# A two-layer network on one core: no meetings between stages, the next batch's norm inside the output projection, the causal mask added by TensorE

**Profiler page.** One profiled execution on the slowest core, in us unless ns is written; L12 is line 12 of the kernel. 1 busy time (PEld: TensorE's weight loads), 2 busy tenths in 40 slices (PEclk: granted clock), 3 DMA queues, 4 the chain that ended last, 5 costly groups with the idle time before them and its releaser, 6 DMA issues.

```text
span 2891.3 us, 42591 instructions
## 1 busy us (share of the span) xinstructions
PE 2705.3 (94%) x15406; PEld 2154.7 (75%) x15406; DVE 1977.0 (68%) x3046; ACT 1465.6 (51%) x2996; POOL 1412.5 (49%) x1020
## 2 busy tenths in 40 slices
PE   6899999999989899988978999999999898999888
PEld 4688888888878577657856888888888685776577
DVE  5799999999972441363467999999999624414534
ACT  5455556555545332373365555555555453324633
POOL 2366666666640233354423766666666403343543
PEclk9899999999999899999989999999999898999999
DMA  3344444444425223205523444444444252221064
GB/s 99 109 160 143 146 152 154 146 155 150 143 95 143 76 80 82 61 1 171 167 66 127 150 157 144 143 150 159 143 152 156 87 142 72 80 81 52 12 189 131
DMA packets 163504, 348.96 MB, mean 121 GB/s; under 512 B 19809, under 2 KB 21601, under 8 KB 162657
## 3 DMA queue, kind: packets, MB, share of 16 engines
q1 hardware_dynamic: 156096, 334.57, 36.5%
q10 hardware_dynamic: 7200, 11.68, 1.2%
HBM read 343.15 MB, written 3.01 MB: 120 GB/s over the span
## 4 chain that ended last, share of the span: by engine, by line
PE 77%; DVE 13%; ACT 4%; issue 2%; POOL 2%; DMA 1%; ACTq 0%; DVEq 0%; SPq 0%; POOLq 0%
PE ps L334 14%; PE ps L336 14%; PE ps L335 14%; PE ps L948 4%; PE ps L970 4%; PE ps L971 4%; PE ps L972 4%; PE ps L1347 3%; PE ps L936 3%; PE ps L1348 3%; PE ps L953 3%; PE ps L924 2%; DVE ps L1138 2%; DVE s_tok L1192 1%; POOL Pm L1960 1%
## 5 line engine op out<-in xcount | busy, mean ns | idle before, releaser
L413 POOL TENSOR_TENSOR w_lo<-raw,w_hi 128x512 fp32r<-128x512 f32 x576 | 843.2, 1472 | 750.9 <-ACT w_hi L406 750.6
L406 ACT ACTIVATE w_hi<-raw 128x512 fp32r<-128x512 f32 (+1 forms) x660 | 413.4, 628 | 556.8 <-PE ps L336 280.4
L334 PE MATMUL ps<-xl,w_hi 128*128 128x512 f32 x1472 | 602.9, 410 | 40.5 <-POOL w_lo L413 25.6
L335 PE MATMUL ps<-xh,w_lo 128*128 128x512 f32 x1472 | 582.5, 396 | 0.0
L336 PE MATMUL ps<-xh,w_hi 128*128 128x512 f32 x1472 | 582.5, 396 | 0.0
L1138 DVE TENSOR_TENSOR_SCAN ps<-eL,ident 128x512 f32<-128x512 f32 x256 | 460.7, 1800 | 0.5
L1051 ACT ACTIVATE Xd<-Xk,to_end 128x64 f32<-128x64 f32 x768 | 222.2, 338 | 355.2 <-DVE Xk L1130 355.2
L334 PEld LDWEIGHTS ps<-xl,w_hi 128*128 128x128 f32 x1472 | 282.5, 192 | 106.7 <-issue 36.7
L1250 POOL TENSOR_TENSOR yacc<-yacc,ysq 128x512 f32<-128x512 f32 x112 | 144.6, 1291 | 435.6 <-ACT ysq L1069 435.6
L336 PEld LDWEIGHTS ps<-xh,w_hi 128*128 128x128 f32 x1472 | 281.3, 191 | 60.8
L335 PEld LDWEIGHTS ps<-xh,w_lo 128*128 128x128 f32 x1472 | 282.8, 192 | 57.4 <-issue 3.4
(11 more groups left out here) (233 smaller groups left out, 4920.3 us busy)
## 6 DMA issues: line engine op xcount, KB each, us to landing
raw<-in_wf SPq DMA_DIRECT2D x576, 256.0 KB, 4.2
eL<-step_decay SPq DMA_DIRECT2D x128, 512.0 KB, 4.2
eC<-chunk_decay SPq DMA_DIRECT2D x128, 384.0 KB, 4.7
raw<-in_wi SPq DMA_DIRECT2D x168, 256.0 KB, 2.7
q_scale<-in_q_scales SPq DMA_DIRECT2D x84, 256.0 KB, 3.5
xt<-in_x ACTq DMA_DIRECT2D x3, 1024.0 KB, 7.9
fx<-in_x ACTq DMA_DIRECT2D x2, 1024.0 KB, 5.3
out_x<-xo ACTq DMA_DIRECT2D x8, 256.0 KB, 2.5
```

What stands on the lines that cost most here:

```text
L334: pe.matmul(out, hi, xlo, start=first, stop=False)
L335: pe.matmul(out, lo, xhi, start=False, stop=False)
L406: act.activation(m.w_hi[:, n % RING, :], src, ACT.Copy).then_inc(s.hi_ready, 1)
L413: pool.tensor_tensor(m.w_lo[:, n % RING, :], src, m.w_hi[:, n % RING, :].bitcast(F32), ALU.subtract).then_inc(s.lo_ready, 1)
```

**Starting point.**

- median of 3 runs: 2892.9 us
- the profiled execution's own time: 2893.07 us
- its span in the profile: 2891.3 us
- TensorE matmuls busy: 2705.3 us (94%)
- TensorE weight loads busy: 2154.7 us (75%)
- VectorE busy: 1977.0 us (68%)
- ScalarE busy: 1465.6 us (51%)
- GpSimd busy: 1412.5 us (49%)
- mean granted TensorE clock: 0.97
- TensorE's share of the chain that ended last: 77%

**Task.**

```python
xn = layernorm(x)
s = mamba2(xn)                    # 128 heads of 64, 8 groups, state 128, chunks of 128
g = silu(ffn(xn))                 # ternary weights, 512 -> 1792 -> 512, scales per row
x = x + s * g
xn = layernorm(x)
s = attention(xn)                 # qkv, two causal convolutions of 3 taps on q and k, mean terms,
                                  # l2 norm, rope, then 16 heads of 64 with 4 kv heads:
#     scores = einsum('bhqd,bhkd->bhqk', q, kg) * scale
#     scores = where(causal, scores, finfo.min)
#     out = einsum('bhqk,bhkd->bhqd', softmax(scores), vg); return out @ w_o.T
g = silu(ffn(xn))                 # int4 weights with a float scale per group of 128
x = x + s * g
```

**Modification.** The meetings are gone; the first norm of the second batch is moved into the first batch's attention stage: x is fetched amid the heads, the mean's products stand ahead of the output projection, the variance's in its middle, the normalising on VectorE follows, and the split into high and low parts stands at the end of the second feed-forward. The scales of the int4 tiles are fetched once q is final, and the first three tiles are scaled and rounded within the output projection. Two more changes: the causal mask is added to the scores by a product of an identity with the mask that accumulates in the same bank, and four more weight tiles are fetched ahead of the scan. Memory is laid out anew so that the buffers that now live at the same time don't overlap (not shown, nor is the removal of names that nothing uses any more). The programs of the four engines at the end call the pieces in the new order, with the first batch's norm ahead of the loop over the batches.

```diff
@@ names, banks and meetings
-N_MEET = 4
-(IN_LN0, AFTER_SCAN, IN_LN1, AFTER_ATT) = range(N_MEET)
...
-def meet(eng, s, b, k):
-    eng.drain().then_inc(s.met, 1)
-    eng.wait_ge(s.met, (b * N_MEET + k + 1) * 4)
-    eng.sem_inc(s.meeting_left, 1)
-LN_MEAN, LN_VAR = 0, 1
+LN_MEAN, LN_VAR = 2, 3
...
@@ the norm ahead of the first stage, split in pieces (all meet() calls in it are gone)
-def ln0_pe(pe, m, s, b):
+def mean0(pe, m, s, b):
     pe.wait_ge(s.x_loaded, (b + 1) * 16)
-    pe.wait_ge(s.ff_hh, b * 2 * MF + 1)
     for k in range(KX):
-        mm = pe.matmul(m.ps[:, LN_MEAN, :], m.mean_w[:, :], m.xt[:, k, :], start=k == 0, stop=k == KX - 1)
+        mm = pe.matmul(m.ps[:, LN_MEAN, :], m.mean_w[:, :], m.xn[:, k, :], start=k == 0, stop=k == KX - 1)
     mm.then_inc(s.ln_mm, 1)
+def variance0(pe, m, s, b):
     for k in range(KX):
         variance(pe, m, s, b, 0, k)
-    meet(pe, s, b, IN_LN0)
+def squares0(act, m, s, b):
     for k in range(KX):
         square(act, m, s, b, 0, k)
+def centre0(dve, m, s, b):
     dve.wait_ge(s.ln_mm, b * 4 + 1)
     for k in range(KX):
-        centre(dve, m, s, b, 0, m.xt, k)
+        centre(dve, m, s, b, 0, m.xn, k)
+def normalise0(dve, m, s, b):
     inverse_deviation(dve, m, s, b, 0)
+    dve.wait_ge(s.ln_rs, b * 2 + 1)
+    for k in range(KX):
+        dve.wait_ge(s.ln_sq, b * 2 * KX + (k + 1))
+        dve.tensor_tensor(m.xn[:, k, :], m.xn[:, k, :], m.rstd[:, :], ALU.mult).then_inc(s.ln_xn, 1)
@@ ln1_pe, ln1_act, ln1_dve
-    meet(pe, s, b, IN_LN1)
...
@@ loads
-FIRST = N_BC + 2
+FIRST = N_BC + RAW
...
-def bc_prepare(act, m, s):
+def bc_prepare(act, m, s, b):
+    act.dma_start(m.xn[:, :, :], m.A["x"][b]).then_inc(s.x_loaded, 16)
...
@@ bc_act
     for i in range(N_BC + 1):
+        if b and 1 <= i <= KX:
+            store(act, m, s, b - 1, i - 1)
+        if i == G:
+            act.wait_ge(s.stored, b * KX * 16 + 1)
...
@@ scan_loads
     def weights(o, n):
-        load_tile(sp, m, s, o.at, n, m.A["wf"][n])
+        if n >= FIRST:
+            load_tile(sp, m, s, o.at, n, m.A["wf"][n])
...
@@ ffn_pe
         if f >= 2:
             pe.wait_ge(s.ff_h, o.h + (f - 1))
+        elif kind == 1:
+            pe.wait_ge(s.s2_copied, b * KX + (f + 3))
+            if f == 1 and b + 1 < NB:
+                pe.wait_ge(s.ln_sd, (b + 1) * 2 + 1)
...
@@ ffn_act
-    if kind == 1:
-        load_x(act, m, number(act, NB - 1 - b), s.x_loaded, m.xt)
-        for k in range(RING):
-            make_hi(act, m, s, start.at, start.base + k)
...
     o = run_stages(act, b, kind, stage)
+    if kind == 1 and b + 1 < NB:
+        act.wait_ge(s.w_used, o.at.tiles + (o.base + N_FFN - 2 + RING))
+        nxt = At(act, b + 1)
+        for k in range(KX):
+            high_part(act, m, s, b + 1, 0, k)
+            if k < 2:
+                make_hi(act, m, s, nxt, k)
...
-    if kind == 1:
-        for k in range(KX):
-            act.wait_ge(s.fo_x, b * 2 * KX + KX + (k + 1))
-            act.dma_start(m.A["out"][bass.ds(b, 1), :, k, :].rearrange("o p t -> p (o t)"),
-                          m.xo[:, k, :]).then_inc(s.stored, 16)
+    if kind == 1 and b + 1 < NB:
+        make_hi(act, m, s, nxt, RING - 1)
+def store(act, m, s, b, k):
+    act.wait_ge(s.fo_x, b * 2 * KX + KX + (k + 1))
+    act.dma_start(m.A["out"][b, :, k, :], m.xo[:, k, :]).then_inc(s.stored, 16)
...
@@ ffn_dve
-    else:
-        for k in range(RING):
-            scale_tile(dve, m, s, start.at, start.base + k)
...
     run_stages(dve, b, kind, stage)
+    if kind == 1 and b + 1 < NB:
+        for k in range(KX):
+            low_part(dve, m, s, b + 1, 0, k)
@@ att_pe: scores, and the output projection
             mm = pe.matmul(m.ps[:, B_S + 2 * (n % 2) + r, 0:(i + 1) * P], m.qf[half, t, i * P:(i + 1) * P],
-                           m.kf[half, t // 4, 0:(i + 1) * P], start=True, stop=True)
+                           m.kf[half, t // 4, 0:(i + 1) * P], start=True, stop=False)
+        if n == 0:
+            pe.wait_ge(s.mask_ready, b + 1)
+        for r in range(2):
+            mm = pe.matmul(m.ps[:, B_S + 2 * (n % 2) + r, i * P:(i + 1) * P], m.ident_r[:, :], m.causal_r[:, :],
+                           start=False, stop=True)
         mm.then_inc(s.s_mm, 1)
...
+    if b + 1 < NB:
+        pe.wait_ge(s.p_ready, first + N_UNITS)
+        mean0(pe, m, s, b + 1)
     pe.wait_ge(s.o_lo, (b + 1) * MQ + 1)
     for mt in range(KX):
+        if mt == 2 and b + 1 < NB:
+            variance0(pe, m, s, b + 1)
@@ att_act
+    act.activation(m.causal_r[:, :], m.causal[:, :], ACT.Copy).then_inc(s.mask_ready, 1)
...
     for now, middle, late in in_units((0, 3, 5)):
+        if now == N_UNITS // 2 and b + 1 < NB:
+            act.wait_ge(s.ln_xl, (b + 1) * 3 * KX)
+            act.wait_ge(s.q_final, row + NF + 1)
+            bc_prepare(act, m, s, b + 1)
...
-            if 2 * mt + half + RING < N_WO:
+            if 2 * mt + half + RING < N_WO + RING:
                 make_hi(act, m, s, at, A_WO + 2 * mt + half + RING)
         act.wait_ge(s.w_used, at.tiles + (A_WO + 2 * mt + 2 + RING))
         act.activation(m.s2[:, mt, :], m.ps[:, mt % 2, :], ACT.Copy).then_inc(s.s2_copied, 1)
+        if mt == 0 and b + 1 < NB:
+            squares0(act, m, s, b + 1)
+        if mt == 2 and b + 1 < NB:
+            deviation(act, m, s, b + 1, 0)
@@ att_dve
-        diag = banks[:, :, i * P:(i + 1) * P]
-        dve.tensor_tensor(diag, diag, m.causal[:, :].unsqueeze(1).to_broadcast([P, 2, P]), ALU.add).then_inc(s.s_masked, 1)
-        dve.wait_ge(s.s_masked, first + (n + 1))
...
+    if b + 1 < NB:
+        centre0(dve, m, s, b + 1)
+    for k in range(RING):
+        scale_tile(dve, m, s, at, BASE_FFN1 + k)
+    if b + 1 < NB:
+        normalise0(dve, m, s, b + 1)
@@ ffn_loads
     base = BASE_FFN0 if kind == 0 else BASE_FFN1
-    for k in range(RAW):
-        load_tile(sp, m, s, at, base + k, m.A["wi0" if kind == 0 else "wi1"][k])
     if kind == 1:
-        sp.wait_ge(s.met, (b * N_MEET + AFTER_ATT + 1) * 4)
+        sp.wait_ge(s.q_final, (b + 1) * NF + 1)
         for k in range(RAW):
             sp.dma_start(m.q_scale[:, k, :], m.A["q_scales"][k:k + 1, :].to_broadcast([P, 512])
                          ).then_inc(s.q_loaded[k], 16)
+    for k in range(RAW):
+        load_tile(sp, m, s, at, base + k, m.A["wi0" if kind == 0 else "wi1"][k])
```

More of the change, by code:

```diff
@@ L69 @@
 N_CONSTANTS = 7
-N_MEET = 4
-(IN_LN0, AFTER_SCAN, IN_LN1, AFTER_ATT) = range(N_MEET)
+UNDER_O = 10700
 class Names:
@@ L98, in place_memory @@
     m.sel = sb("sel", [P, 2, P], F32R)
+    m.ident_r = sb("ident_r", [P, P], F32R)
     m.eps = sb("eps", [P, 2])
     m.unused = sb("unused", [P, 4 * NB * NJ])
+    m.fs = sb("fs", [P, 2 * MF + KX])
     m.raw = sb("raw", [P, RAW, 512])
@@ L117, in place_memory @@
         m.dtt = sb("dtt", [P, NC, H], scope=scope)
-        m.jp = sb("jp", [P, PJ, TILES], scope=scope)
-        m.bcp = sb("bcp", [P, 2 * G, 5], scope=scope)
         m.yacc = sb("yacc", [P, T], scope=scope)
@@ L134, in place_memory @@
             m.adt_tok = sb("adt_tok", [P, NC - 1, H], scope=inner)
+            m.BT = sb("BT", [P, G, T], scope=inner)
+            m.jp = sb("jp", [P, PJ, TILES], scope=inner)
+            m.bcp = sb("bcp", [P, 2 * G, 5], scope=inner)
             m.ea = sb("ea", [P, 1], scope=inner)
@@ L138, in place_memory @@
             m.alog = sb("alog", [P, 1], scope=inner)
-            m.BT = sb("BT", [P, G, T], scope=inner)
         with ExitStack() as inner:
@@ L156, in place_memory @@
         m.causal = sb("causal", [P, P], scope=scope)
+        m.causal_r = sb("causal_r", [P, P], F32R, scope)
         m.att_b = sb("att_b", [P, 2 * (MQ + MK)], scope=scope)
@@ L173, in place_memory @@
             m.nn = sb("nn", [P, T], scope=inner)
-            m.n_safe = sb("n_safe", [P, T], scope=inner)
             m.rn = sb("rn", [P, T], scope=inner)
@@ L186, in place_memory @@
             m.rs = sb("rs", [P, 4, 2], scope=inner)
+            m.w_f = sb("w_f", [P, RING, 512], scope=inner)
+            m.q_scale = sb("q_scale", [P, RAW, 512], scope=inner)
+            m.sq = sb("sq", [P, KX, T], scope=inner)
     with ExitStack() as scope:
+        m.gg = sb("gg", [P, KX, T], scope=scope)
+        m.gt = sb("gt", [P, KX, T], scope=scope)
+        m.xo = sb("xo", [P, KX, T], scope=scope)
         m.fx = sb("fx", [P, KX, T], scope=scope)
-        m.fs = sb("fs", [P, 2 * MF + KX], scope=scope)
+        m.staged = sb("staged", [P, 2, P], scope=scope)
+        sb("under_oh_ol", [P, UNDER_O], scope=scope)
         m.gs = sb("gs", [P, 2, T], scope=scope)
@@ L193, in place_memory @@
         m.hl = sb("hl", [P, 2, T], F32R, scope=scope)
[L194 to L202, removed]
     m.ps = ctx.enter_context(nc.psum_tensor("ps", [P, 8, 512], F32))
@@ L219, in place_semaphores @@
     s.w_scaled = sem("w_scaled")
-    s.met = sem("met")
-    s.meeting_left = sem("meeting_left")
     s.ln_mm = sem("ln_mm")
@@ L281, in place_semaphores @@
     s.s_mm = sem("s_mm")
```

(86 more changed lines are left out.)

**After the run.** Change in run time: -2.7%.

The changed kernel takes 2814.41 us (median of 4 runs, 2811.48 to 2815.46) against 2893.13 us for the kernel before in the same session (2890.89 to 2895.38). The ratio is 0.9726 with a 95% interval from 0.9709 to 0.9743: 78.7 us faster. The forecast was 2845 us with a range of 2822 to 2866 us, so the direction was right and the gain was 1.6 times what was expected. The profiled execution spans 2813.1 us, against 2891.3 us before: 78.2 us less, which is what the traces have to explain.

The account below looks back on a forecast made before the run. The prediction took TensorE to bound the kernel nearly everywhere, so its standstills count. Terms: 18 + 14 + 10 + 2 + 6 - 2 = 48 us, from 2892.9 to 2845 us, range 2822 to 2866.

Parts of the forecast that it names:

- The scales: Third stage to fourth: TensorE waits for the first weight tile, its scales fetched after the meeting; about 18 us over two batches.
- The boundary of the batches: Between batches: about 21 of 26 us go, mean and variance come back inside the output projection; net about 14 us.
- The second norm: Second norm: the meeting holds the first variance product 6.7 us per batch; without it, about 10 us gained in all.
- The heads: Attention heads: mask moves from VectorE to nearly full TensorE at 0.15 us per product; gain about 2 us in both batches.
- The fear on the other side: Heads: 128 mask products at 0.45 us each cost 58 us on TensorE, kernel near 2902 us; called unlikely, slower 0.04.
- the lump of 6 us: Other meetings, four weight tiles fetched earlier ahead of the scan, and fewer cold matmuls: together perhaps 6 us gained.
- fewer cold matmuls: Fewer matmuls at low clock, no place named; counted within the perhaps 6 us, without a size of its own.
- The deduction that wasn't due: Heads: six transfers issued by ScalarE amid them may take 2 us back.

**Why the prediction was right in direction and wrong in size.**

**The main cause.** The kernel became 78.7 us faster because TensorE, its bounding engine, stands idle or at low clock for much less time at the joints between the stages. Cutting the two traces at the same instructions gives 78.1 us: 18.8 us net at the boundary of the batches, 18.1 us from the scales of the int4 tiles, 15.4 us ahead of the scan, 11.5 us in the second norm, 6.7 us from the scan to the norm's mean, 4.5 us in the second feed-forward, 3.4 us in the heads, and -0.3 us elsewhere. No single part carries it. Each larger part was undone by itself in the changed kernel, and the stretches grew back by 17.3 us (norm at the batch start: 2835.4 us), 19.0 us (scales late, with the slower feed-forward behind them: 2837.0 us), 15.0 us (four tiles late: 2834.6 us), 14.2 us (two meetings put back: 2829.9 us) and 5.6 us (mask on VectorE: 2821.4 us). These add up to 71.1 us, against 78.1 us for the whole.

**The scales, right.** The argument was that TensorE waits 9 us in each batch for the first int4 weight tile, since its scales were fetched only after the meeting: 18 us. It measured 9.1 us in the first batch (31.6 us against 22.5 us in the kernel that has the norm's products elsewhere) and 9.0 us in the second. With only the scales late again and no meeting, TensorE's wait for the low part of weight tiles rose from 7.8 to 21.6 us, and the stretches grew by 6.9 and 7.2 us. So the late transfer with its chain through three engines was 14.1 of the 18.1 us, and the meeting mainly what the transfer waited for; the other 4 us were not taken apart.

**The boundary of the batches, right in kind, 4.8 us too low.** The forecast let 21 of 26 us go and 7 us come back in the output projection. In fact 24.2 us went, since the first projection, whose inputs and weights are ready, runs at full clock and takes 2.6 us to the next product. And 5.4 us came back, 3.7 us for the variance and only 1.7 us for the mean, which filled part of a wait. With the norm put back at the start of the batch, without a meeting, the boundary is 25.3 us long and TensorE is busy in 14.59 of 26 us there; the meeting was not what cost.

**The second norm, right.** The forecast of 10 us measured 11.5 us. The argument was that the norm's meeting held the first variance product until all four pieces were centred and split. With this meeting and the one after the scan put back, TensorE's wait at the first variance product was 12.9 us in two pieces, and the stretch from the mean to the first scores was 4.9 and 5.8 us longer.

**The heads, right.** The forecast was that moving the mask pays only 2 us because TensorE itself is nearly full there, at an estimated 0.15 us for each product. A product takes about 0.14 us (0.27 us pass from the first of a unit's two mask products to TensorE's next work), the heads gained 3.4 us (apart from the 1.7 us that the norm's mean takes there now), and 5.6 us were lost when the mask went back to VectorE. The two sizes differ by 2.2 us, and no run separates why; the granted clock in the heads was 0.96 in the kernel before and 0.93 to 0.94 both in the changed kernel and in the one with the mask on VectorE. The Trainium skill, page "TensorE: Matmul & The Clock Gate", section "Wait — 56ns, not 53.3ns?", has back-to-back matmuls of 128 columns start 55.6 ns apart at full clock. The trace lies above that, at about 0.14 us, with a weight load before each product. The fear on the other side, 0.45 us for each product and a kernel of 2902 us, did not come true.

**The step that failed: the lump of 6 us.** The forecast put the other meetings, the four weight tiles fetched ahead of the scan and the fewer cold matmuls (matmuls at the lower clock) together at "perhaps 6 us", without a row for any of them. They measured 26.6 us: 15.4 us ahead of the scan, 6.7 us between the scan and the second norm's mean, 4.5 us in the second feed-forward. This is 20.6 of the 30 us that the forecast missed; of the rest, 4.8 us are the boundary, 2 us a deduction for transfers that wasn't due, and about 1.5 us each the second norm and the heads. With the early tiles alone put into the kernel before, it went from 2893.5 to 2875.9 us (15.6 us by the stretch); with them alone taken out of the changed kernel, the stretch was 15.0 us longer.

The mechanism ahead of the scan is a late transfer at the head of ScalarE's queue, and the trace of the kernel before had a row for it. ScalarE rounds tile 18, the first that had been requested late, before it does the last convolution and copies of the stage; the tile was requested only after the decays had been stored. These are ScalarE's instructions in the kernel before, from its timeline (start, us, line, instruction, idle before it and what ended it):

```profile
99.17 0.58 ACT L659 ACTIVATE Btok<-ps 128x512 f32<-128x512 f32 x1
106.65 0.63 ACT L406 ACTIVATE w_hi<-raw 128x512 fp32r<-128x512 f32 x1 [6.89 <-DMA raw<-in_wf]
107.18 0.76 ACT L596 ACTIVATE CT<-ps,bcp 128x512 f32<-128x512 f32 x1
107.84 0.62 ACT L757 ACTIVATE CT<-CT 128x512 f32<-128x512 f32 x1
108.36 0.58 ACT L659 ACTIVATE Btok<-ps 128x512 f32<-128x512 f32 x1
```

And in the changed kernel:

```profile
101.45 0.63 ACT L393 ACTIVATE w_hi<-raw 128x512 fp32r<-128x512 f32 x1 [1.77 <-PE ps L333]
101.99 0.76 ACT L580 ACTIVATE CT<-ps,bcp 128x512 f32<-128x512 f32 x1
102.65 0.62 ACT L749 ACTIVATE CT<-CT 128x512 f32<-128x512 f32 x1
```

The convolution starts 5.2 us earlier (101.99 for 107.18). The stretch became 7.3 us shorter in the first batch, and the other 2 us lie behind this point: from here to the scan's first transposes it is 12.3 us in the kernel before and 10.0 us in the changed one. There TensorE stood idle for part of the time and at a granted clock of 0.73, where now it is busy throughout at 1.00 (windows of the kernel before, then of the changed one):

```profile
107.00:119.50 12.50, 9.46 (x45) 8.00 (x45) 8.50 (x12) 6.86 (x13) 4.85 (x4) 0.73 0.38 146
```

```profile
101.90:112.00 10.10, 10.10 (x65) 8.83 (x65) 8.51 (x12) 6.77 (x13) 4.92 (x4) 1.00 0.70 220
```

The Trainium skill, page "Perfetto Trace Analysis", section "Tensor Engine Instruction (MATMUL, LD_WEIGHTS)", calls the queues of ScalarE, VectorE and GpSimd strict first in, first out; the trace agrees, as ScalarE's two instructions behind the rounding came forward with it. TensorE's own waits didn't give this away: they named ScalarE's copy (`Btok`, 8.1 us over three waits), and the stall behind the copy is listed only under ScalarE, as 13.9 us in two waits for a weight transfer. Of the waits, the forecast had read TensorE's alone.

**The lump's other two parts.** The meeting after the scan, put back, made the stretch up to the second norm's mean 2.3 and 1.2 us longer. The rest of its 6.7 us is 0.2 us in the first batch and 3.0 us in the second, and isn't traced to an edit; it goes with the level of the clock. The stretch opens with 16 transposes, always after a wait of 2.92 us. In the second batch they took 3.16 us in the kernel before and 1.96 us in the changed one; the line of the kernel before is

```profile
2303.39 3.16 PE L1019 MATMUL ps<-ident,s_tok 128*128 128x128 f32 x16 [2.92 <-DVE s_tok L1192]
```

With the four tiles late again the stretch measured 90.9 and 93.5 us, against 93.6 and 90.8 us in the changed kernel, with the same instructions in it: the low level had moved from one batch to the other. So these 3 us may be luck; what sets the level at that place, no run shows.

The second feed-forward took 118.6 and 117.1 us before and 115.6 us after, and 118.4 and 117.7 us with the scales late again. TensorE is busy throughout in all of them, with the same number of products within the few records that a trace can lack; only the granted clock differs. These are its windows in the first batch, before and after:

```profile
1328.40:1447.00 118.60, 118.58 (x505) 96.94 (x506) 51.76 (x69) 42.94 (x70) 55.15 (x41) 0.97 0.60 178
```

```profile
1308.40:1424.00 115.60, 115.60 (x506) 94.75 (x505) 58.12 (x75) 45.77 (x76) 56.91 (x42) 1.00 0.58 174
```

So the 4.5 us are the forecast's "fewer cold matmuls": where TensorE no longer stands idle for 9 us ahead of the feed-forward, it starts it at full clock.

**The deduction that wasn't due.** The 2 us taken off for ScalarE's six transfers amid the heads measured about 0.3 us: in the kernel with the norm at the start of the batch, where its mean isn't in the way, the first batch's heads, with the transfers, took 89.1 us and the second batch's, without them, 88.8 us.

**What to carry to other kernels.**

A wait of the bounding engine names only the last link; where it names another engine, look at what that engine waited for. Here one transfer requested too late, for which ScalarE waited ahead of work that didn't need it, cost about 7.5 us in each batch. At a joint between stages, ask which transfer, rounding or norm starts only there, and start it one stage earlier. The two meetings that were put back cost 1 to 6 us each time; what was issued only behind a meeting, or stood in a place where nothing else was left to do, cost more here. In a forecast every part of a change gets a row and a number of its own, even the one-line part.

**What the runs showed of the hardware.**

The granted clock at the start of the first feed-forward, from the windows view of the kernel before:

```profile
868.00:878.00 10.00, 9.09 (x31) 7.08 (x30) 2.13 (x3) 3.45 (x7) 0.00 (x0) 0.71 0.50 154
```

Against 0.87 in the changed kernel, for 10 us about the same place. That the same work can meet either level of the clock shows best in the changed kernel's own two batches. These are the 16 transposes of the scan's result, from its timeline:

```profile
858.01 3.67 PE L1011 MATMUL ps<-ident,s_tok 128*128 128x128 f32 x16 [2.92 <-DVE s_tok L1184]
...
2247.64 1.96 PE L1011 MATMUL ps<-ident,s_tok 128*128 128x128 f32 x16 [2.92 <-DVE s_tok L1184]
```

The windows view of it has the granted clock over each:

```profile
858.00:861.30 3.30, 3.29 (x16) 3.29 (x17) 0.69 (x1) 1.03 (x2) 0.00 (x0) 0.50 0.00 0
2247.60:2249.30 1.70, 1.66 (x15) 1.67 (x16) 0.54 (x1) 0.69 (x2) 0.00 (x0) 1.00 0.03 10
```

The clock is at 1.2 GHz (0.50) in the first batch and at 2.4 GHz (1.00) in the second, after the same 2.92 us wait, and the whole stretch is 93.6 and 90.8 us long. In the kernels timed here, without the meeting after the scan, it was 90.8 to 90.9 us where these transposes took 1.96 or 1.97 us, 92.6 us where they took 2.75 or 2.87 us, and 93.5 to 93.6 us where they took 3.67 or 3.68 us. A joint between stages can thus cost 2 to 3 us more or less than the edit at it explains. That sets a floor on what a single trace can resolve there.
